# Cross-attention and mixture-of-experts layer: a reordered beginning, an earlier low half in the pairs, and expert weights loaded with two steps in flight

**Profile.** The page is one execution under the profiler, slowest core; times in us unless marked ns, Lnnn a source line. Parts: engine busy times, 40 slices in busy tenths (PEclk is TensorE's granted clock), DMA queues, the critical chain, the costliest instruction groups (busy, mean ns, idle before and its releaser), DMA issues.

```text
span 720.3 us, 14632 instructions
## 1 busy us (share of the span) xinstructions
PE 649.8 (90%) x4993; PEld 580.0 (81%) x4993; DVE 299.6 (42%) x661; ACT 363.6 (50%) x1149; POOL 295.6 (41%) x337
## 2 busy tenths in 40 slices
PE   5999999999999997999528998998999899899993
PEld 4776787788778776898516998998999899899993
DVE  5367537735753556546003222332333233333331
ACT  3478528733863586454005335554655365445551
POOL 5466518863885393554770001212222122122222
PEclk9899999999999999999757999999999999999998
DMA  9771343454355331000831137987889698877640
GB/s 283 216 213 45 98 125 118 144 151 124 128 162 161 118 118 59 1 1 25 302 111 39 60 104 253 275 236 248 240 252 261 190 290 258 271 193 241 192 133 2
DMA packets 67585, 115.99 MB, mean 161 GB/s; under 512 B 8668, under 2 KB 38140, under 8 KB 67388
## 3 DMA queue, kind: packets, MB, share of 16 engines
q1 hardware_dynamic: 45596, 64.24, 29.0%
q10 hardware_dynamic: 14672, 42.02, 17.0%
q0 software_dynamic: 7248, 8.81, 6.3%
HBM read 82.34 MB, written 33.62 MB: 161 GB/s over the span
## 4 chain that ended last, share of the span: by engine, by line
PE 65%; DMA 13%; issue 7%; DVE 6%; POOL 4%; ACT 4%; SPq 1%; ACTq 0%; DVEq 0%; POOLq 0%
PE bank_s L1276 13%; DMA aT_lo<-w2s 10%; PE bank_m L238 6%; PE bank_m L239 6%; PE bank_m L240 6%; PE bank_s L1095 4%; PE bank_o L1123 4%; PE bank_q L238 2%; PE bank_t L1107 2%; PE bank_q L239 2%; PE bank_q L240 2%; PE bank_t L240 2%; PE bank_t L238 2%; PE bank_s L1090 2%; PE bank_t L239 2%
## 5 line engine op out<-in xcount | busy, mean ns | idle before, releaser
L982 ACT ACTIVATE hbT<-bank_s,b_col 128x128 f32<-128x128 f32 x312 | 88.9, 368 | 126.3 <-PE bank_s L1276 117.3
L506 POOL TENSOR_TENSOR nop<-nop 128x1 f32<-128x1 f32 x39 | 7.2, 184 | 257.4 <-DVE yw L818 257.4
L871 ACT ACTIVATE pr<-bank_s,nmax 128x120 f32<-128x120 f32 x256 | 88.3, 373 | 41.2 <-DVE nmax L578 41.1
L801 DVE TENSOR_TENSOR hh_lo<-hbT,hh_hi 128x512 fp32r<-128x512 f32 x78 | 54.0, 692 | 122.0 <-ACT hh_hi L987 120.0
L238 PE MATMUL bank_m<-aT_hi,hh_hi 128*128 x312 | 92.3, 296 | 10.3 <-SPq L363 9.5
L406 POOL TENSOR_TENSOR pr<-pr,rsum 128x480 f32<-128x480 f32 x64 | 62.7, 987 | 77.8 <-DVE rsum L582 77.4
L239 PE MATMUL bank_m<-aT_lo,hh_hi 128*128 x312 | 89.3, 286 | 0.0
L240 PE MATMUL bank_m<-aT_hi,hh_lo 128*128 x312 | 89.3, 286 | 0.0
L1276 PE MATMUL bank_s<-xsT,w1b 128*128 128x128 f32 x608 | 72.8, 279 | 2.0 <-ACT xsT L991 2.0
L1276 PEld LDWEIGHTS bank_s<-xsT,w1b 128*128 128x128 f32 x608 | 71.1, 196 | 2.4 <-issue 2.2
L238 PEld LDWEIGHTS bank_m<-aT_hi,hh_hi 128*128 128x128 f32 x312 | 60.6, 194 | 11.2 <-issue 11.2
(11 more groups left out here) (260 smaller groups left out, 1596.0 us busy)
## 6 DMA issues: line engine op xcount, KB each, us to landing
w1b<-in_L_ffn_W ACTq DMA_DIRECT2D x18, 1024.0 KB, 6.4
wq_raw<-in_L_ffn_W ACTq DMA_DIRECT2D x9, 1024.0 KB
wo_raw<-in_L_ffn_W ACTq DMA_DIRECT2D x9, 1024.0 KB
praw<-in_L_ffn_W SPq DMA_DIRECT2D x32, 256.0 KB, 2.9
w2s<-zg_hi SPq DMA_DIRECT2D x32, 256.0 KB, 3.6
w2s<-zg_lo SPq DMA_DIRECT2D x32, 256.0 KB, 3.7
aT_hi<-w2s SPq DMA_DIRECT2D x32, 256.0 KB
aT_lo<-w2s SPq DMA_DIRECT2D x32, 256.0 KB
```

What stands on the lines that cost most here:

```text
L801: nc.vector.tensor_tensor(hh_lo[:, i % 2, q, :], hbT[:, i % 2, q, :], hh_hi[:, i % 2, q, :].bitcast(F32), ALU.subtract).then_inc(s["hh_lo_ ...
L871: last = nc.scalar.activation(pr[:, n % 2, h, t, :], bank_s[h][:, t * SK:(t + 1) * SK], ACT.Exp, bias=nmax[st], accum_out=ssum[st])
L982: last = nc.scalar.activation(hbT[:, i % 2, f, :], bank_h[h][:, c * P:(c + 1) * P], ACT.Silu, bias=b1_col[:, i % 2, f:f + 1])
```

**Timings so far.**

| | us |
|---|---|
| median of 3 runs | 723.6 (719.09 to 725.11) |
| the profiled execution | 721.98 |
| its span, first to last instruction | 720.3 |
| beginning and pairs | 0 to 289 |
| shared expert and routing | 289 to 430 |
| experts, 39 blocks | 430 to 710, then the last output DMA |

**Reference program.**

```python
x = x + xattn(layernorm(x), ctx, ctx, mask)   # B=8, S=256, C=256; 120 keys; 16 heads of 64
x = x + ffn(layernorm(x))                     # 2048 tokens
# xattn: q=Q@Wq+bq, k=K@Wk+bk, v=V@Wv+bv (256 -> 1024)
#        softmax(q k^T / 8, masked) v, then @ Wo + bo (1024 -> 256)
# ffn:   top 2 of 8 experts by softmax(x@Wg), weights normalised
#        expert e: silu(x@W1[e]+b1[e]) @ W2[e] + b2[e]   (256 -> 1024 -> 256)
#        plus 0.1 * (silu(x@Ws1+bs1) @ Ws2 + bs2) for every token
```

**Modification.** Three places change.

*Beginning.* ACT splits the rows before pieces 1 and 2. DVE makes the low halves of pieces 0 and 1 (before: 1, 2 and 3), with the split of the rows and the mask between them; POOL makes those of 2 and 3 before its other work, and of 4 and 5 only after the first `scale`. PE gets 4 warming transposes before `key(0)` and 10 between `key(0)` and `query(0)`.

*Pairs.* On DVE `a_lo(n-2)` moves ahead of `maxima(n)` (pairs 2 to 7 of each group; in pairs 0 and 1 it stood there already). On ACT the layer norms are cut in two: `ln2` 2 tiles after `exps` of pair 2 and 2 before `exps` of pair 3; `ln1` 3 tiles after `exps` of pair 5 and 1 before `exps` of pair 6.

*Experts.* Steps alternate between two semaphores, so that SP waits for step p-2 before it issues step p: two steps are in flight. PE raises g2 once before its first block, which makes the wait for `1 + startsi` end one block earlier; DVE's wait (L812) is raised by one to match. `rows_t(1)` moves ahead of `expert_up(0)`.

```diff
@@ SP
-                for e in range(1, NE):
+                def landed(e, part):
+                    sp.wait_ge(s[("we_in0", "we_in1")[part % 2]], 32 * (e * STEPS // 2 + part // 2 + 1))
+                for e in range(NE):
                     if e >= 2:
                         sp.wait_ge(s["g2"], 1 + sp.value_load(startsi[0:1, e - 1:e], min_val=0, max_val=NBLK))
-                    for part in range(NF // W2_PART):
+                    for part in range(STEPS if e else 0):
+                        if part >= 2:
+                            landed(e, part - 2)
                         load_expert(e, part)
-                        sp.wait_ge(s["we_in"], (e * NF // W2_PART + part + 1) * 32)
+                    for part in (STEPS - 2, STEPS - 1):
+                        landed(e, part)
                     sp.sem_inc(s["we_ready"], 1)
@@ POOL
                 rsqrt(0)
-                piece_lo(0)
+                for i in (2, 3):
+                    piece_lo(i)
...
                     scale(n)
+                    if n == 0:
+                        for i in (4, 5):
+                            piece_lo(i)
@@ DVE
+                piece_lo(0)
+                x_turned(0)
+                add_mask(0)
                 piece_lo(1)
-                add_mask(0)
-                x_turned(0)
...
+                    if n >= 2 and p >= 2:
+                        a_lo(n - 2)
                     maxima(n)
...
                     reciprocals(n, 0)
-                    if n >= 2 and p >= 2:
-                        a_lo(n - 2)
                     reciprocals(n, 1)
@@ ACT
-                for i in range(3):
-                    piece_hi(i)
+                piece_hi(0)
                 x_turned(0)
+                piece_hi(1)
...
+                    if g and p == 3:
+                        ln2(g - 1, range(2, GT))
+                    if g + 1 < G and p == 6:
+                        ln1(g + 1, range(3, GT))
                     exps(n)
@@ PE
+                warm(4)
                 key(0)
+                warm(10)
                 query(0)
...
+                pe.sem_inc(s["g2"], 1)
                 rows_t(0)
+                rows_t(1)
                 expert_up(0)
-                rows_t(1)
```

More of the change, by code:

```diff
@@ L120, in xattn_moe_kernel @@
         W2_PART = 2
+        STEPS = NF // W2_PART
         AHEAD = 8
@@ L193, in xattn_moe_kernel @@
                    ztp z_hi z_lo lgt lgc xb2 ws1_in ws2_in ws1_hi ws1_lo ws2_hi ws2_lo hp silu h_hi h_lo_pool h_lo_dve yp ysum outst
-                   rexp rdve rpre scat placed ebready b2in we_in we_ready xsT_p xsT_c g1 b1_c hsilu hh_hi_s hh_lo_s p_in0 p_in1 p_hi p_lo p_hi_out p_lo_out g2 yadd yw_s added nopped""".split()
+                   rexp rdve rpre scat placed ebready b2in we_in0 we_in1 we_ready xsT_p xsT_c g1 b1_c hsilu hh_hi_s hh_lo_s p_in0 p_in1 p_hi p_lo p_hi_out p_lo_out g2 yadd yw_s added nopped""".split()
         s = {n: sem(n) for n in names}
@@ L281, in load_expert @@
                         sp.dma_start(home[:, e % 2, q, :].bitcast(F32), w2s[(half * NE + e) * P:(half * NE + e + 1) * P, q.start * C:q.stop * C]
-                                     .rearrange("p (f c) -> p f c", c=C)).then_inc(s["we_in"], 16)
+                                     .rearrange("p (f c) -> p f c", c=C)).then_inc(s[("we_in0", "we_in1")[part % 2]], 16)
                 def load_raw(c):
@@ L436, in _ @@
                     add_bo(0, h)
-                for i in (4, 5):
-                    piece_lo(i)
                 nc.gpsimd.iota(iotas[:, 0:NE], pattern=[[-1, NE]], base=NE, channel_multiplier=0).then_inc(s["iot"], 1)
@@ L628, in _ @@
                 k_out(0)
-                piece_lo(2)
                 for n in range(N):
@@ L648, in _ @@
                         k_out(1)
-                        piece_lo(3)
                     if g + 1 < G and p == PAIRS - 1:
@@ L811, in _ @@
                     e = dve.value_load(ebi[0:1, 0, i:i + 1], min_val=0, max_val=NE - 1)
-                    dve.wait_ge(s["g2"], i + 1)
+                    dve.wait_ge(s["g2"], i + 2)
                     nc.vector.tensor_tensor(yb[:, i % 2, :], bank_y[:, 0:C], b2_bc[:, bass.ds(e, 1), :].rearrange("p a c -> p (a c)"),
@@ L857, in q_out, with normalize, ln1, ln2 @@
                                          scale=SCALE).then_inc(s["q_s"], 1)
-                def normalize(tile, done, stat, dst):
+                def normalize(tile, done, stat, dst, tiles):
                     act.wait_ge(s["dv_nb"], stat + 1)
-                    for t in range(GT):
+                    for t in tiles:
                         nc.scalar.activation(dst(t), tile(t), ACT.Identity, bias=nbias[:, t:t + 1], scale=rstd[:, t:t + 1]).then_inc(s[done], 1)
+                def ln1(g, tiles):
+                    normalize(lambda t: xg[:, t, :], "ln1", ln1_stat(g), lambda t: xg[:, t, :], tiles)
+                def ln2(g, tiles):
+                    normalize(lambda t: xall[:, g * GT + t, :], "ln2", ln2_stat(g), lambda t: xrows[:, g * GT + t, 0:C], tiles)
                 def exps(n):
@@ L895, in _ @@
                 c_turned(0)
-                for i in range(3):
-                    piece_hi(i)
+                piece_hi(0)
                 x_turned(0)
+                piece_hi(1)
                 act.wait_ge(s["b_t"], 1)
                 nc.scalar.activation(bias_t[:, :], bank_s[1][:, 0:NBIAS], ACT.Copy).then_inc(s["biased"], 1)
+                piece_hi(2)
                 act.wait_ge(s["bq_s"], 1)
@@ L935, in _ @@
                     if g and p == 2:
-                        normalize(lambda t: xall[:, (g - 1) * GT + t, :], "ln2", ln2_stat(g - 1), lambda t: xrows[:, (g - 1) * GT + t, 0:C])
+                        ln2(g - 1, range(2))
                     if g + 1 < G and p == 5:
                         act.wait_ge(s["xbo"], 2 * (g + 2))
-                        normalize(lambda t: xg[:, t, :], "ln1", ln1_stat(g + 1), lambda t: xg[:, t, :])
+                        ln1(g + 1, range(3))
                     if g + 1 == G and 2 <= p < 6:
@@ L1036, in project_values @@
                     pe.wait_ge(s["ct_lo"], g + 1)
-                    pe.wait_ge(s["w_lo"], 2 + h)
+                    pe.wait_ge(s["w_lo_pool"], 1 + h)
                     if g and h == 0 and b == 1:
@@ L1052, in query @@
                     else:
-                        pe.wait_ge(s["w_lo"], 1)
+                        pe.wait_ge(s["w_lo"], 2)
                     if n == PAIRS // 2:
-                        pe.wait_ge(s["w_lo_pool"], 2)
+                        pe.wait_ge(s["w_lo_pool"], 3)
                     for k in range(KC):
@@ L1067, in key @@
                     if n == 0:
-                        pe.wait_ge(s["w_lo_pool"], 1)
+                        pe.wait_ge(s["w_lo"], 1)
                     if n == PAIRS // 2:
-                        pe.wait_ge(s["w_lo_pool"], 3)
+                        pe.wait_ge(s["w_lo_pool"], 4)
                     if n:
@@ L1127, in project_out @@
                 def project_out(g):
-                    pe.wait_ge(s["w_lo_pool"], 7)
+                    pe.wait_ge(s["w_lo_pool"], 8)
                     if g + 1 < G:
```

2 lines of the change are left out of this document (removed).

**Predicted.** PE, busy 90% of the span, was taken as the bound, with idle and low-clock time to win. 721.98 - 14.7 + 4.6 - 0.7 - 3.7 - 1.8 = 705.7, predicted as 706 us; own range 701 to 711, 8-in-10 range 696 to 714.

**After the run.** The edit saved 2.7% of the run time.

| | us |
|---|---|
| before, median of 4 runs beside it | 721.35 (718.26 to 725.11) |
| after, median of 4 runs | 702.68 (699.45 to 705.88) |
| ratio, 95% interval | 0.973 (0.969 to 0.977) |
| profiled execution: before / after | 721.98 / 705.88 |
| its span: before / after | 720.3 / 703.5 |

The change makes the kernel 2.7% faster. The prediction was 706; the profiled execution of after, 705.88, is the slowest of its four.

A forecast was written before the change was run, and what follows sets the result against it.

The forecast's parts named there:

- The three waits and their clock loss go: -14.7: Expert blocks: beginning W2 one block earlier ends three `expert_down` waits and their clock loss, -14.7 us (bounds 0 and -14.7).
- W1 behind two steps of W2: Expert blocks: W1 loads meet one more queued W2 step, one load per expert for 7 experts, +4.6 us (bounds 0, +15).
- taking turns would protect W1: Expert loads: DMA engines alternate between queues by packet, so the added W2 step would cost W1 nothing.
- rival of a clean load: Expert blocks: W1 is never late, its present 0.8 us goes too, clock stays up; 697.5 us, chance 0.30.
- `rows_t(1)`, -0.7: First expert blocks: PE's 2.0 us wait for ACT's row copy shrinks by roughly a third, -0.7 us (bounds 0, -2.0).
- Pairs, -3.7: Pairs: `a_lo` ahead of the maxima lets `attend` begin earlier; half the gain taken, -3.7 us (bounds -7.5, +4.3).
- The maxima are not delayed: Pairs, step 4: the 0.72 us low half ends by about 46.85, in DVE's idle time before the maxima at 47.00.
- Beginning, -1.8: Beginning: warming transposes may raise PE's clock, half of 3.7 us taken, -1.8 us (bounds 0 or +2.4, and -3.7).
- The query begins as before, 0: Beginning: piece 1's low half, made after split rows and mask (1.48 us), is ready near 16.1, so 0 gain.
- I take half: Beginning: of 3.7 us possible at 2.4 GHz, half is counted, since PE's 2 idle us might still lower the clock.
- rival of pairs without gain: Pairs and beginning: the `attend` wait moves to the exponentials and the clock still falls; 711 us, chance 0.13.
- slower rival: Expert blocks: three W1 loads per expert come 2.1 us late, lowering PE's clock, 78 us added; 779 us, chance 0.03.

The follow-up runs named there:

- e1: The kernel before, with only the W2 load begun one block earlier, one step in flight: 706.85 us, ratio 0.974.
- e5: The changed kernel unaltered, run again beside other runs: 705.73 us, ratio 0.975.
- e3: The kernel before with the whole W2 edit (begun earlier, two steps in flight), beginning and pairs as before: 711.7 us, ratio 0.983.
- e7: The changed kernel without both pairs edits (`a_lo` behind the first copies, norms undivided): 711.33 us, ratio 0.982.
- e12: The changed kernel with `a_lo` ahead of the maxima but the norms undivided: 710.47 us, ratio 0.982.
- e10: The changed kernel (two in flight) with W1 issued before `silu` and `bias(i + 2)` ahead of DVE's wait for the scatter: 699.48 us, ratio 0.968.
- e4: The changed kernel with all four W2 steps of an expert in flight: 732.65 us (720.9 to 734.0), no ratio formed.
- e6: The changed kernel with one W2 step in flight instead of two: 700.1 us, ratio 0.970.
- e9: e6 with W1 issued before `silu` in ACT's loop: 700.24 us, ratio 0.968.

**Why the prediction was right, and where not.**

- *Blocks.* "The three waits and their clock loss go: -14.7": held; no wait of `expert_down` is left in blocks 2 to 37 and the clock there is 1.00. W2 begun earlier suffices for it (e1), as the step argued with 6.62 us against 3.2. Two blocks fell outside the foreseen 6.62 to 7.5: block 20 with 8.1 and block 29 with 7.7.
- *"W1 behind two steps of W2", +4.6.* Somewhat low but of the right size: 5.2 above the floor (6.3 in e5, 5.2 to 7.7 in all six profiles with the earlier beginning) against 0.8 us of W1 wait that before had as well. The direction was right too: e3 against e1 is +7.5, inside the bounds 0 to 15. But the working named half of the cause. W1 was late 3 times, not 7. The rest comes by the scatter, DVE's wait, the bias columns and `silu`; that path stood in no step. The reading that taking turns would protect W1, on which the rival of a clean load leant, was wrong. So the number was right partly by luck.
- *`rows_t(1)`, -0.7.* Measured -1.95 on blocks 0 and 1, but 1.6 of that is the clock: e1 and e3, without this edit, take 12.7 us where before took 14.3, as the matmuls of the second `expert_up` took 3.81 us instead of 5.44. The edit itself is worth 12.7 - 12.4 = 0.3. PE waits 1.32 us for `silu(0)` where it had waited 1.99 for the rows, as foreseen.
- *Pairs, -3.7.* At like time at 1.2 GHz 2 to 4; in the two profiled executions nothing, since after's ran 13.4 us at 1.2 GHz and before's 3.4. This term was the one hidden in the span. By medians after's second timing is 5.6 under e7, part of which may be the clock. "The maxima are not delayed" holds for the step that was read, but in 17 of 24 steps they start late, which the step had priced for some of them; maxima that begin later stood among the signs of being wrong, and the term was right in size all the same. The step said that the split norms "only move ACT's work by a step"; e12 shows that the gain hangs on them.
- *Beginning, -1.8.* Mis-sized: -4.7. Two steps failed. "The query begins as before, 0": it began 1.7 us earlier; 1.1 of that is the mask, which took 0.40 us and not 1.48. And "I take half" of the clock's 3.7: from the query to `scores(1)` 3.0 us went, though PE waits 1.32 us for ACT there instead of 0.85.
- The rival of a clean load, 697.5, was refuted for after, but comes near e10 (699.5). Of the rival of pairs without gain the part on the pairs comes true in e12, for `a_lo` alone. The slower rival's mechanism is real; in e4's profiled execution the blocks lie 32.6 us above their floor, more than the 20.9 us that the rival set as the whole gain, but that execution took 12 us more than e4's fastest, which was no slower than before. At two steps the price is far from that.
- The terms miss by -2.9 (beginning), +3.7 (pairs, as profiled), -1.2 (blocks 0 and 1) and -0.7 (the other blocks), which nearly cancel. That 705.7 lies within 0.2 us of the profiled 705.88 is therefore luck; the median lies 3 us under it.

**What to carry to other kernels.**

When a load is late, begin it earlier before you deepen it: a second transfer in flight took time from other queues' loads and stores, while the earlier beginning alone removed every such wait. When a transfer's share rises, look for the buffers that its neighbours free (here the output's scatter), and keep small work that others wait for ahead of a wait on such a buffer. When an instruction is moved to the front of a queue, the one that it waits for may have to be moved as well: the low half ahead gained only together with the divided norms.

**What the hardware showed unexpectedly.**

Some DVE instructions last far longer beside a large POOL instruction. The 128x8 scale at 14.41 took 2.36 us beside POOL's 2.38 us piece; of before, where POOL's work ended as it began:

```profile
16.61 0.15 DVE L627 TENSOR_SCALAR bias_t<-bias_t 128x8 f32<-128x8 f32 x1
```

The query's output on ACT waited for it, and the first `scores` waited 1.32 us for that. The mask took 1.48 us beside POOL's work (3.68 us in two instructions from 12.96) and 0.40 without it. It goes both ways: POOL's addition of 128x512 took 2.26 us there and 1.30 in after. Not every DVE instruction is hit: the low halves of the turned rows, with one input from bank_q or bank_o, took 0.68 us beside the same POOL work and 0.68 in after without it. No run varied this alone.

The granted clock fell to 1.2 GHz for 0 to 13.7 us inside the pairs, with and without the edits there, though PE was busy 96 to 98% of that stretch in every kernel shown here. e5 and after are one kernel, with 6.8 and 13.4 us. Among kernels with the same pairs it comes with up to 4 us of spread, 247.6 us without such time (e6) and 251.6 with 13.6 us of it (e9), which no edit explains. Its cause stays open, and so does the reason why the DMA engines let the depth of one queue delay another.
